# GpSimd issues the last four of head 14's block transfers, and two high halves of head 15 stand ahead of the last output weights' on ScalarE

## Chip, cores and metric

One Trainium2 chip, all 8 of its cores. The metric is the device time in microseconds (us) of the slowest core. Times are medians of several executions. The program holds no transfer between cores: each of the 8 works alone and the slowest one sets the time.

## What is computed

A pre-norm transformer layer in float32: `x` is `(4, 1024, 256)`, 16 heads of 128, causal attention, and beside it a feed-forward branch, both on the normalised input.

```
xn = layernorm(x)
q, k, v = (xn @ W).reshape(b, s, 16, 128) for W in Wq, Wk, Wv
probs = softmax(where(causal, q k^T * 128 ** -0.5, -inf))
attn = (probs @ v).reshape(b, s, 2048) @ Wo
ffn = layernorm(relu(xn @ up_w)**2 @ down_w + (xn @ expert_w) * sum(top2(xn @ gate_w))) * gamma + beta
out = x + attn + ffn
```

## The kernel before

**Tiling.** Core pair `c // 2` takes one of the four sequences. The keys come in 8 tiles of 128, and within each tile a core owns 64 of the queries, so that it has 512 queries in four tiles of 128 (`QT = 4`) against up to 1024 keys. Every product runs as three passes over a high and a low half of each operand (`three`, line 578: low x high, high x low, high x high, in fp32r). ScalarE makes the high half (`hi`, line 753), and VectorE or GpSimd subtracts it from the original to get the low half (`low`, line 504).

**Steps.** The work is a list of steps `(kind, head, part, bank)`: `PROLOGUE`, a `PERIOD` that is repeated for each head, and `EPILOGUE`. In `EPILOGUE` head -1 is head 15, -2 head 14, -3 head 13; weights steps count pairs of heads, so that `("weights", -1, 3, None)` is the last pair's output weights. Each engine walks through the same list and issues what is its own of each step, so the place in the list is the place in every engine's queue. Nothing is reordered behind it. The kinds that matter here:
- `scores`, `exp`: `q k^T`, the mask and the row maximum (VectorE), the exponential (ScalarE).
- `flip`: VectorE transposes the probabilities in blocks of 32x32 (line 999) into `blocks0` (even heads) or `blocks1` (odd heads).
- moving the blocks: 16 transfers for each head (`move`, line 470), from 32 partitions of `blocks` into 32 partitions of `moved0` or `moved1`; together they complete the transposition. SyncE (SP) issues all 16 for the heads 0 to 14. For head 15 SyncE issues the 8 even ones (line 473), and GpSimd the 8 odd ones (line 555, at the step `("moves", -1, 0, None)`). `wait_moved` makes ScalarE's `part` 0 and TensorE's last `pv` of a head wait for all 16.
- `part`: one key tile of the turned probabilities is split, high half by ScalarE out of `moved`, low half by GpSimd up to head 13 and by VectorE for heads 14 and 15 (line 1008). There are three buffers, so part `i` waits for the `pv` three parts earlier. The first two parts of head 15 are turned by TensorE instead (`turn`, line 701), and are split out of PSUM (low half at line 1006).
- `pv`: the product with `v` (six parts by line 578, and the last, `pv` 6, covers two key tiles straight out of `moved`, line 727). `out`: the split of its result (line 1014). `wo`: the product with the output weights, and VectorE's addition to `acc` (line 1029).
- `weights`: the split of the next weights; the high half is `w_hi`, the low half `w_lo` comes from GpSimd. The step `("weights", -1, 3, None)` waits on ScalarE for the end of `("wo", -3, 1)`, which is the last user of the old ones; the next user is `("wo", -2, 0)` of head 14.

**Names in the rows.** `xq_eg_or_moved` is `moved0` (heads 0, 2, ... 14), `down_or_moved` is `moved1`; `blocks_or_down_raw` is `blocks0`, `blocks_or_relu` is `blocks1`; `up_or_pT` holds the halves of the turned probabilities and of `pv`'s result; `v_or_hidden` and `v` are the values; `w_raw_or_others` the raw weights.

Of the kernel before, what the change touches and what calls it, by code (L numbers as in the profile page):

```python
# [17 lines left out]
HEADS, P = 16, 128  # L18
# [17 lines left out]
OUT_BANK = 6  # L36
LAST_BANKS = (1, 0)
TURNED = 2
SMALL_BANK = 2
TAIL = NT - 2  # L40
GROUP = 32
# [64 lines left out]
    ("part", -3, 0, None), ("scores", -1, 0, None), ("v", -1, 1, 3), ("scores", -1, 1, None), ("wo", -4, 0, 5), ("pv", -3, 0, None),  # L106
    ("exp", -1, 0, None), ("part", -3, 1, None), ("part", -3, 2, None), ("scores", -1, 2, None), ("part", -3, 3, None), ("exp", -1, 1, None),
    ("flip", -1, 1, None), ("pv", -3, 1, None), ("scores", -1, 3, None), ("pv", -3, 2, None),
    ("exp", -1, 2, None), ("flip", -1, 2, None), ("pv", -3, 3, None), ("part", -3, 4, None), ("part", -3, 5, None),
    ("exp", -1, 3, None), ("flip", -1, 3, None), ("moves", -1, 0, None), ("v", -1, 2, 4), ("pv", -3, 4, None), ("wo", -4, 1, 0),  # L110
    ("pv", -3, 5, None), ("pv", -3, 6, None), ("out", -3, 0, None), ("part", -2, 0, None), ("part", -2, 1, None), ("v", -1, 3, 1),
    ("part", -2, 2, None), ("turn", -1, 0, 7), ("turn", -1, 1, 5), ("wo", -3, 0, 3), ("part", -2, 3, None), ("pv", -2, 0, None),
# [52 lines left out]
def layer_kernel(nc, x, x_own, w, up_w, down_w, eg_w, causal, gamma, beta, out):  # L165
    with ExitStack() as ctx:  # L166
# [3 lines left out]
        def sem(name):  # L170
            return ctx.enter_context(nc.semaphore(name))
# [76 lines left out]
        s_flip, s_pthi, s_ptlo, s_pv = (sem(n) for n in ("blocks_turned", "pT_hi_made", "pT_lo_made", "pv_done"))  # L248
        s_moved = [sem("blocks_moved0"), sem("blocks_moved1")]
        s_turned = sem("last_head_turned")  # L250
        s_last_by_sp, s_last_by_pool = sem("last_blocks_moved_by_sp"), sem("last_blocks_moved_by_pool")
        s_ptlo_pool = sem("pT_lo_made_by_pool")
        s_othi, s_otlo = sem("oT_hi_made"), sem("oT_lo_made")
        s_wo, s_acc = sem("wo_done"), sem("acc_added")
# [34 lines left out]
            seen = slice(slot_of(1, 1) * GROUP if n == HEADS - 1 else 0, SLOTS * GROUP)  # L289
            return target[:, :, a, seen], source[:, :, b, seen]  # L290

        def wait_last_blocks(engine):

            engine.wait_ge(s_flip, 4 * (HEADS - 1) + 3)
            engine.wait_ge(s_pv, pv_count(HEADS - 3, TAIL))

        def qk_out(h, u, parts):

# [55 lines left out]

        def wait_moved(engine, n):

            if n == HEADS - 1:
                engine.wait_ge(s_last_by_sp, 8 * GROUPS * GROUPS)
                engine.wait_ge(s_last_by_pool, 8 * GROUPS * GROUPS)
            else:  # L360
                engine.wait_ge(s_moved[n % 2], 16 * GROUPS * GROUPS * (n // 2 + 1))

        def qk_count(n, i):

# [73 lines left out]
        def _(sp):  # L438
# [18 lines left out]
            for n in range(HEADS - 1):  # L457

                sp.wait_ge(s_flip, 4 * n + 4)
                if n == 0:  # L460
                    sp.wait_ge(s_ex, QT)
                    sp.wait_ge(s_up, 8)
                    sp.wait_ge(s_qk, 3)
                    wait_own(sp)
                elif n == 1:
                    sp.wait_ge(s_dn, QT)
                else:
                    sp.wait_ge(s_pv, pv_count(n - 2, TAIL))
                for m in range(GROUPS * GROUPS):
                    sp.dma_start(*move(n, m)).then_inc(s_moved[n % 2], 16)  # L470
            wait_last_blocks(sp)
            for m in range(0, GROUPS * GROUPS, 2):
                sp.dma_start(*move(HEADS - 1, m)).then_inc(s_last_by_sp, 16)
            for i in range(1, QT):
                sp.wait_ge(s_acc, 2 * (HEADS - 1) + i)
                if i == 1:
# [6 lines left out]
        def _(pool):  # L483
# [31 lines left out]
            for kind, n, i, where in STEPS:  # L515
# [21 lines left out]
                elif kind == "hid":  # L537
                    j, cols = 4 * n + i, slice(i * 512, (i + 1) * 512)
                    pool.wait_ge(s_hhi, j + 1)
                    low(hid_lo[:, cols], relu[:, 2 + j % 2, :], hid_hi[:, cols]).then_inc(s_hlo, 1)  # L540
                elif kind == "weights":
                    split_low(n, i)
                elif kind == "part" and lo_by_pool(n, i):
                    pool.wait_ge(s_pthi, TAIL * n + i + 1)
                    lo = P * (i // 2)
                    h, l = parts(i, lo)
                    low(by_slot(l), moved_of(n, i), by_slot(h)).then_inc(s_ptlo_pool, 1)
                elif kind == "fin" and n == QT // 2 - 1:

                    pool.wait_ge(s_moments, 4)  # L550
                    deviations(pool, link, slice(0, QT)).then_inc(s_rstd, 1)
                elif kind == "moves":
                    wait_last_blocks(pool)
                    for m in range(1, GROUPS * GROUPS, 2):
                        pool.dma_start(*move(n, m)).then_inc(s_last_by_pool, 16)
                elif kind == "wo" and (n, i) == (HEADS - 1, 0):
                    pool.wait_ge(s_acc, 2 * n - 1)
                    pool.wait_ge(s_scaled, 1)
                    pool.tensor_tensor(acc[:, 0, :], acc[:, 0, :], last_sum, ALU.add).then_inc(s_acc_pool, 1)
                elif kind == "beta":  # L560
                    pool.wait_ge(s_gb, 32)
                    pool.wait_ge(s_xt, QT)
                    for t in range(QT):
                        pool.tensor_tensor(acc[:, t, :], acc[:, t, :], gb[:, 1, :], ALU.add).then_inc(s_beta, 1)
# [527 lines left out]
```

## Time and profile before

| | |
|---|---|
| median of 3 timed executions | 293.74 us (293.05, 293.74, 296.2) |
| profiled execution, its own time | 293.44 us |
| its slowest core's span (core 2) | 291.6 us |
| spans of the 8 cores | 290.3 to 291.6 us |
| TensorE busy on core 2 | 285.2 us, 98% of the span |
| granted clock, mean of each core | 0.997 to 1.000 of full speed |

The time is that of the slowest core, and the profiled execution's time is 1.84 us longer than that core's span from first to last instruction (293.44 - 291.6). Each core has a time axis of its own from its first instruction, so that a moment of one core is compared with another's by its distance from a common event. TensorE's busy time is modelled and counts overlapping matmuls as busy, so its gaps are read from the timeline, not from the share.

### The profile page before, as it was taken

The numbers are of one execution on the slowest core, as the hardware profiler recorded it, in microseconds if no ns is written. First come the engines' busy times: TensorE is split into PE (matmuls) and PEld (weight loads), VectorE is DVE, ScalarE is ACT, GpSimd is POOL, SyncE is SP. The second block draws the span as 40 slices with busy tenths as digits, with TensorE's granted clock in tenths as the row PEclk, the third lists the DMA queues.
The fourth block names the chain that finished last, engine by engine and source line by source line (L and its number), as shares of the span: only waits on it lengthen the run. The fifth ranks groups of instructions, "written<-read, shape, count | busy, mean of one in ns | idle before, by whom it ended". The sixth has DMA issues, their size and how long they took to land.

```text
span 291.6 us, 5476 instructions; the slowest of 8 cores (290.3 to 291.6 us)
## 1 busy us (share of the span) xinstructions
PE 285.2 (98%) x1805; PEld 259.4 (89%) x1805; DVE 219.8 (75%) x491; ACT 187.7 (64%) x392; POOL 172.4 (59%) x192
## 2 busy tenths in 40 slices
PE   7999999999999999999999999999999999999895
PEld 7989998898989898989898998989898989899894
DVE  4894663687789687868787787778776878587694
ACT  2687656547857575767657775858485847577562
POOL 1477829637577957195828683667548553647511
PEclk9999999999999999999999999999999999999999
DMA  6969223606463637263724454374625351515511
GB/s 191 233 168 133 19 73 89 165 0 158 128 155 84 152 91 179 59 146 97 160 84 124 130 137 116 76 178 115 141 67 148 84 134 36 125 42 141 139 30 72
DMA packets 25468, 33.54 MB, mean 115 GB/s; under 512 B 4832, under 2 KB 21856, under 8 KB 25312
## 3 DMA queue, kind: packets, MB, share of 16 engines
q1 hardware_dynamic: 22944, 25.45, 34.2%
q0 software_dynamic: 2496, 7.74, 12.0%
q8 instruction: 15, 0.25, 0.4%
q14 instruction: 13, 0.11, 0.2%
HBM read 12.20 MB, written 0.52 MB: 44 GB/s over the span
## 4 chain that ended last, share of the span: by engine, by line
PE 90%; SPq 4%; DVE 1%; issue 1%; DMA 1%; ACT 1%; DVEq 0%; POOL 0%; POOLq 0%; ACTq 0%
PE ps L578 85%; SPq L470 4%; PE ps L587 2%; PE ps L727 2%; DMA xq_eg_or_moved<-blocks_or_down_raw 1%; PE ps L592 1%; PE ps L604 1%; DVE acc_y L1029 1%; ACT up_or_pT L753 0%; ACT prob_or_up_raw L840 0%; DVE up_or_pT L1008 0%; DVE blocks_or_down_raw L999 0%; DVE up_or_pT L1006 0%; PE ps L596 0%; DVEq L166 0%
## 5 line engine op out<-in xcount | busy, mean ns | idle before, releaser
L504 POOL TENSOR_TENSOR w_lo<-w_raw_or_others,w_hi 128x512 fp32r<-128x512 f32 x32 | 41.6, 1301 | 37.3 <-ACT w_hi L753 37.2
L504 POOL TENSOR_TENSOR up_or_pT<-xq_eg_or_moved,up_or_pT 128x512 fp32r<-128x512 f32 (+2 forms) x42 | 41.9, 1020 | 33.9 <-ACT up_or_pT L753 33.7
L840 ACT ACTIVATE prob_or_up_raw<-ps,neg_max 128x256 f32<-128x256 f32 (+1 forms) x64 | 50.5, 789 | 14.0 <-DVE neg_max L985 13.8
L985 DVE CUSTOM_DVE_ANT_0 ps<-ps,mask 128x256 f32<-128x256 f32 (+1 forms) x64 | 52.3, 836 | 6.2 <-PE ps L578 5.2
L504 POOL TENSOR_TENSOR up_or_pT<-down_or_moved,up_or_pT 128x512 fp32r<-128x512 f32 (+2 forms) x42 | 42.1, 1015 | 18.5 <-ACT up_or_pT L753 18.3
L753 ACT ACTIVATE qk_hi<-ps 128x512 fp32r<-128x512 f32 x48 | 28.3, 596 | 25.6 <-PE ps L578 24.3
L939 DVE TENSOR_TENSOR qk_lo<-ps,qk_hi 128x512 fp32r<-128x512 f32 x32 | 22.1, 690 | 26.1 <-ACT qk_hi L753 26.0
L578 PE MATMUL ps<-w_lo,xT_hi 128*128 128x256 f32 x128 | 37.4, 292 | 0.0
L578 PE MATMUL ps<-xT_hi,w_hi 128*128 128x512 f32 x92 | 36.4, 395 | 0.0
L578 PE MATMUL ps<-w_hi,xT_lo 128*128 128x256 f32 x128 | 36.3, 284 | 0.0
L578 PE MATMUL ps<-xT_hi,w_lo 128*128 128x512 f32 x92 | 36.2, 394 | 0.0
L578 PE MATMUL ps<-xT_lo,w_hi 128*128 128x512 f32 x92 | 36.2, 394 | 0.0
L578 PE MATMUL ps<-w_hi,xT_hi 128*128 128x256 f32 x128 | 36.0, 281 | 0.0
L578 PE MATMUL ps<-qk_hi,qk_lo 128*128 128x512 f32 (+1 forms) x96 | 34.3, 358 | 0.0
L578 PE MATMUL ps<-qk_hi 128*128 128x512 f32 (+1 forms) x96 | 34.2, 357 | 0.0
L578 PE MATMUL ps<-qk_lo,qk_hi 128*128 128x512 f32 (+1 forms) x96 | 34.2, 356 | 0.0
L753 ACT ACTIVATE up_or_pT<-xq_eg_or_moved 128x512 fp32r<-128x512 f32 (+2 forms) x48 | 23.5, 521 | 14.6 <-PE ps L578 11.1
L999 DVE STREAM_TRANSPOSE blocks_or_down_raw<-prob_or_up_raw 128x512 f32<-128x512 f32 (+1 forms) x48 | 27.6, 604 | 6.8 <-ACT prob_or_up_raw L840 5.3
L578 PE MATMUL ps<-up_or_pT,v_or_hidden 128*128 128x256 f32 (+7 forms) x156 | 29.9, 318 | 1.4 <-DVE up_or_pT L1008 0.8
L753 ACT ACTIVATE up_or_pT<-down_or_moved 128x384 fp32r<-128x384 f32 (+2 forms) x46 | 22.4, 517 | 13.1 <-PE ps L578 11.7
L578 PE MATMUL ps<-up_or_pT,v 128*128 128x512 f32 (+5 forms) x144 | 29.7, 326 | 0.0
L999 DVE STREAM_TRANSPOSE blocks_or_relu<-prob_or_up_raw 128x512 f32<-128x512 f32 (+1 forms) x46 | 26.3, 599 | 4.4 <-ACT prob_or_up_raw L840 4.4
(122 smaller groups left out, 647.2 us busy)
## 6 DMA issues: line engine op xcount, KB each, us to landing
xq_eg_or_moved<-blocks_or_down_raw SPq DMA_DIRECT2D x128, 80.0 KB, 2.5
down_or_moved<-blocks_or_relu SPq DMA_DIRECT2D x112, 80.0 KB, 2.1
w_raw_or_others<-w POOLq DMA_DIRECT2D x28, 256.0 KB, 3.8
w_raw_or_others<-w SPq DMA_DIRECT2D x4, 256.0 KB, 7.4
prob_or_up_raw<-up_w SPq DMA_DIRECT2D x2, 512.0 KB, 8.8
blocks_or_down_raw<-down_w SPq DMA_DIRECT2D x1, 1024.0 KB, 5.4
acc_y<-x_own SPq DMA_DIRECT2D x2, 256.0 KB, 3.6
w_raw_or_others<-x SPq DMA_DIRECT2D x2, 256.0 KB, 6.2
```

The costliest lines, as they stand in the source:

```text
L470: sp.dma_start(*move(n, m)).then_inc(s_moved[n % 2], 16)
L504: return pool.tensor_tensor(dst, raw, high.bitcast(F32), ALU.subtract)
L578: mm = pe.matmul(dst, w_parts[a], m_parts[c], start=first and i == 0, stop=final and i == 2)
L587: pe.transpose(bank(0, 0, P), ident[:, :], ident[:, :])
L592: pe.transpose(bank(0, 0, P), ident[:, :], ident[:, :])
L604: mm = pe.transpose(bank(where, (k * len(tiles) + a) * P, P), xn_tile(t)[:, k * P:(k + 1) * P], ident[:, :])
L727: mm = pe.matmul(bank(pieces[-1][0], OWN - queries, queries), v[:, h], moved_of(n, i + a)[:, 0, GROUPS - queries // GROUP:, :], start=Fals ...
L753: return act.activation(dst, src, ACT.Copy, scale=scale)
L840: act.activation(prob_at(i), sc_cols(i), ACT.Exp, bias=neg_max[:, at:at + 1], scale=-1.0, accum_out=prob_sum[:, at:at + 1]).then_inc(s_exp, 1)
L939: ins = dve.tensor_tensor(qk_out(n, i, qk_lo), qk_in(n, i, where), h, ALU.subtract)
L985: dve.tensor_tensor_reduce(out=sc_cols(i), in0=sc_cols(i), in1=mask[:, S - 2 * P * (i + 1):S], scale=1.0, scalar=MASKED, op0=ALU.add, op1= ...
L999: ins = dve.transpose(blocks_of(n, gs, i), keys)
```

## The change

`MOVES_BY_POOL` says for each head which of the 16 transfers GpSimd issues: none for heads 0 to 13, the last four (12 to 15) for head 14, and the eight odd ones for head 15 as before. SyncE issues the others. A new step `("moves", -2, 0, None)` stands in `EPILOGUE` behind head 13's last `part`. `wait_moved` waits for two semaphores for head 14, where it waited for one. The step `("weights", -1, 3, None)` goes from ahead of `("part", -1, 0)` to behind `("part", -1, 1)`.

```diff
+MOVES_BY_POOL = ((),) * (HEADS - 2) + (tuple(range(12, 16)), tuple(range(1, 16, 2)))
...
-    ("exp", -1, 2, None), ("flip", -1, 2, None), ("pv", -3, 3, None), ("part", -3, 4, None), ("part", -3, 5, None),
+    ("exp", -1, 2, None), ("flip", -1, 2, None), ("pv", -3, 3, None), ("part", -3, 4, None), ("part", -3, 5, None), ("moves", -2, 0, None),
...
-    ("part", -1, 0, 7), ("pv", -2, 3, None), ("pv", -2, 4, None), ("part", -1, 1, 5), ("pv", -2, 5, None), ("pv", -2, 6, None),
+    ("part", -1, 0, 7), ("pv", -2, 3, None), ("pv", -2, 4, None), ("part", -1, 1, 5), ("weights", -1, 3, None), ("pv", -2, 5, None), ("pv", -2, 6, None),
...
+        def wait_late_blocks(engine, n):
+
+            engine.wait_ge(s_flip, 4 * n + (3 if n == HEADS - 1 else 4))
+            engine.wait_ge(s_pv, pv_count(n - 2, TAIL))
...
+            by_pool = len(MOVES_BY_POOL[n])
             if n == HEADS - 1:
-                engine.wait_ge(s_last_by_sp, 8 * GROUPS * GROUPS)
-                engine.wait_ge(s_last_by_pool, 8 * GROUPS * GROUPS)
+                engine.wait_ge(s_last_by_sp, 16 * (GROUPS * GROUPS - by_pool))
             else:
-                engine.wait_ge(s_moved[n % 2], 16 * GROUPS * GROUPS * (n // 2 + 1))
+                engine.wait_ge(s_moved[n % 2], 16 * (GROUPS * GROUPS * (n // 2 + 1) - by_pool))
+            if by_pool:
+                engine.wait_ge(s_by_pool[n % 2], 16 * by_pool)
...
                 for m in range(GROUPS * GROUPS):
-                    sp.dma_start(*move(n, m)).then_inc(s_moved[n % 2], 16)
-            wait_last_blocks(sp)
-            for m in range(0, GROUPS * GROUPS, 2):
-                sp.dma_start(*move(HEADS - 1, m)).then_inc(s_last_by_sp, 16)
+                    if m not in MOVES_BY_POOL[n]:
+                        sp.dma_start(*move(n, m)).then_inc(s_moved[n % 2], 16)
+            wait_late_blocks(sp, HEADS - 1)
+            for m in range(GROUPS * GROUPS):
+                if m not in MOVES_BY_POOL[HEADS - 1]:
+                    sp.dma_start(*move(HEADS - 1, m)).then_inc(s_last_by_sp, 16)
...
                 elif kind == "moves":
-                    wait_last_blocks(pool)
-                    for m in range(1, GROUPS * GROUPS, 2):
-                        pool.dma_start(*move(n, m)).then_inc(s_last_by_pool, 16)
+                    wait_late_blocks(pool, n)
+                    for m in MOVES_BY_POOL[n]:
+                        pool.dma_start(*move(n, m)).then_inc(s_by_pool[n % 2], 16)
```

How it moves the queues, at three places. The line numbers of the changed kernel are a few higher: 475 and 479 answer to 470 and 473, 561 to 555, 510 to 504, 759 to 753.

GpSimd, from head 13's last low halves to the end. Before:

```order
L504 TENSOR_TENSOR up_or_pT<-down_or_moved1,up_or_pT 128x384 [waits pT_hi_made] x2
L504 TENSOR_TENSOR up_or_pT<-down_or_moved1,up_or_pT 128x256 [waits pT_hi_made] x2
L555 DMA down_or_moved1<-blocks1_or_relu 32x2x192 [waits pv_done,blocks_turned]
L555 DMA down_or_moved1<-blocks1_or_relu 32x2x192 x7
L504 TENSOR_TENSOR w_lo<-w_raw_or_others,w_hi 128x512 [waits weights_hi3]
L559 TENSOR_TENSOR acc_y<-acc_y,blocks0_or_down_raw 128x256 [waits last_sum_scaled,acc_added]
```

Now:

```order
L510 TENSOR_TENSOR up_or_pT<-down_or_moved1,up_or_pT 128x384 [waits pT_hi_made] x2
L510 TENSOR_TENSOR up_or_pT<-down_or_moved1,up_or_pT 128x256 [waits pT_hi_made] x2
L561 DMA xq_eg_or_moved0<-blocks0_or_down_raw 32x2x320 [waits pv_done,blocks_turned]
L561 DMA xq_eg_or_moved0<-blocks0_or_down_raw 32x2x320 x3
L561 DMA down_or_moved1<-blocks1_or_relu 32x2x192 [waits pv_done,blocks_turned]
L561 DMA down_or_moved1<-blocks1_or_relu 32x2x192 x7
L510 TENSOR_TENSOR w_lo<-w_raw_or_others,w_hi 128x512 [waits weights_hi3]
L565 TENSOR_TENSOR acc_y<-acc_y,blocks0_or_down_raw 128x256 [waits last_sum_scaled,acc_added]
```

Four transfers of head 14 stand between head 13's last low half and head 15's eight transfers.

SyncE, from head 14's transfers to the outputs. Before:

```order
L470 DMA xq_eg_or_moved0<-blocks0_or_down_raw 32x2x320 [waits pv_done,blocks_turned]
L470 DMA xq_eg_or_moved0<-blocks0_or_down_raw 32x2x320 x15
L473 DMA down_or_moved1<-blocks1_or_relu 32x2x192 [waits pv_done,blocks_turned]
L473 DMA down_or_moved1<-blocks1_or_relu 32x2x192 x7
L479 DMA out<-acc_y 128x512 [waits acc_added_by_pool,acc_added]
```

Now:

```order
L475 DMA xq_eg_or_moved0<-blocks0_or_down_raw 32x2x320 [waits pv_done,blocks_turned]
L475 DMA xq_eg_or_moved0<-blocks0_or_down_raw 32x2x320 x11
L479 DMA down_or_moved1<-blocks1_or_relu 32x2x192 [waits pv_done,blocks_turned]
L479 DMA down_or_moved1<-blocks1_or_relu 32x2x192 x7
L485 DMA out<-acc_y 128x512 [waits acc_added_by_pool,acc_added]
```

Head 14's row counts 1 + 11 transfers in place of 1 + 15; head 15's and the outputs' are as they were.

ScalarE, from head 14's last high halves (`up_or_pT<-xq_eg_or_moved0`) over the last output weights' (`w_hi`) and head 15's first two (`up_or_pT<-ps`, x2) to head 14's `out` (`up_or_pT<-ps`) and head 15's part 2. Before:

```order
L753 ACTIVATE up_or_pT<-xq_eg_or_moved0 128x256 [waits pv_done] x2
L753 ACTIVATE w_hi<-w_raw_or_others 128x512 [waits wo_done,weights_loaded3]
L753 ACTIVATE up_or_pT<-ps 128x512 [waits pv_done,last_head_turned] x2
L753 ACTIVATE up_or_pT<-ps 128x512 [waits pv_done]
L753 ACTIVATE up_or_pT<-down_or_moved1 128x384 [waits pv_done,last_blocks_moved_by_pool,last_blocks_moved_by_sp]
```

Now:

```order
L759 ACTIVATE up_or_pT<-xq_eg_or_moved0 128x256 [waits pv_done] x2
L759 ACTIVATE up_or_pT<-ps 128x512 [waits pv_done,last_head_turned] x2
L759 ACTIVATE w_hi<-w_raw_or_others 128x512 [waits wo_done,weights_loaded3]
L759 ACTIVATE up_or_pT<-ps 128x512 [waits pv_done]
L759 ACTIVATE up_or_pT<-down_or_moved1 128x384 [waits pv_done,blocks_moved1_by_pool,last_blocks_moved_by_sp]
```

The two high halves and `w_hi` have changed places. TensorE's and VectorE's queues are in the same order as before.

## Rows read from the trace of the kernel before

**Rows 1.** Page: busy time, share of the span and instructions of each engine.

```profile
PE 285.2 (98%) x1805; PEld 259.4 (89%) x1805; DVE 219.8 (75%) x491; ACT 187.7 (64%) x392; POOL 172.4 (59%) x192
```

**Rows 2.** Span and granted clock of two cores (columns named in the row).

```profile
core 0: 291.3 us, clock 0.999
...
core 2: 291.6 us, clock 1.000
```

**Rows 3.** Chain that ended last, core 2: start us, us, what.

```profile
266.66 2.05 SPq L470
...
271.31 2.92 DMA xq_eg_or_moved<-blocks_or_down_raw
...
274.25 0.64 ACT up_or_pT L753
...
279.80 0.70 DVE up_or_pT L1006
```

**Rows 4.** Timeline of core 2, 259 to 278 us: start us, us, engine, line, tile.

```profile
259.94 11.96 SPq L470 DMA_DIRECT2D xq_eg_or_moved<-blocks_or_down_raw  x16
...
267.99 1.46 POOL L504 TENSOR_TENSOR up_or_pT<-down_or_moved,up_or_pT 128x256 fp32r<-128x256 f32 x2 [0.70 <-ACT up_or_pT L753]
...
271.29 0.57 PE L727 MATMUL ps<-down_or_moved,v_tail_or_eg_raw 128*128 128x128 f32 x4
...
272.00 5.13 SPq L473 DMA_DIRECT2D down_or_moved<-blocks_or_relu  x8
...
272.86 4.28 POOL L555 DMA_DIRECT2D down_or_moved<-blocks_or_relu  x8 [3.41 <-PE ps L727]
...
275.76 2.08 PE L578 MATMUL ps<-up_or_pT,v_or_hidden 128*128 128x512 f32 x9 [0.82 <-DVE up_or_pT L1008]
```

**Rows 5.** Timeline of core 0, 260 to 282 us.

```profile
260.17 11.56 SPq L470 DMA_DIRECT2D xq_eg_or_moved<-blocks_or_down_raw  x16
...
271.51 0.57 PE L727 MATMUL ps<-down_or_moved,v_tail_or_eg_raw 128*128 128x128 f32 x4
...
273.23 1.15 ACT L753 ACTIVATE up_or_pT<-xq_eg_or_moved 128x512 fp32r<-128x512 f32 x2 [0.51 <-DMA xq_eg_or_moved<-blocks_or_down_raw]
...
275.00 1.99 PE L578 MATMUL ps<-up_or_pT,v_or_hidden 128*128 128x512 f32 x9
...
279.78 1.63 PE L578 MATMUL ps<-up_or_pT,v_or_hidden 128*128 128x256 f32 x12 [0.56 <-DVE up_or_pT L1006]
```

**Rows 6.** GpSimd's transfers, core 2: line 555 (ns min/median/max), then idle before line 501's 28.

```profile
L555 POOL DMA_DIRECT2D down_or_moved<-blocks_or_relu x8: 533/538/570, 272.9 to 276.6; - x8
...
DMA to landing us min/median/max: 1.9/2.1/2.3
...
  POOL w_lo L504: 8.3, 28
```

**Rows 7.** Issues by line: KB each and median us to landing.

```profile
xq_eg_or_moved<-blocks_or_down_raw SPq DMA_DIRECT2D x128, 80.0 KB, 2.5
```

**Rows 8.** Timeline of core 2, 278 to 282.2 us.

```profile
278.39 0.72 PE L578 MATMUL ps<-up_or_pT,v_or_hidden 128*128 128x320 f32 x4
...
278.65 0.63 ACT L753 ACTIVATE w_hi<-w_raw_or_others 128x512 fp32r<-128x512 f32 x1 [0.36 <-PE ps L578]
...
278.73 0.87 DVE L1029 SCALAR_TENSOR_TENSOR acc_y<-ps,prob_rcp,acc_y 128x256 f32<-128x256 f32 x2
...
279.19 1.55 ACT L753 ACTIVATE up_or_pT<-ps 128x512 fp32r<-128x512 f32 x3
...
279.36 1.27 POOL L504 TENSOR_TENSOR w_lo<-w_raw_or_others,w_hi 128x512 fp32r<-128x512 f32 x1 [2.23 <-ACT w_hi L753]
...
280.63 1.63 PE L578 MATMUL ps<-up_or_pT,v_or_hidden 128*128 128x256 f32 x12 [0.56 <-DVE up_or_pT L1006]
...
281.00 0.68 DVE L1014 TENSOR_TENSOR up_or_pT<-ps,up_or_pT 128x512 fp32r<-128x512 f32 x1
...
282.10 0.28 PE L578 MATMUL ps<-w_lo,up_or_pT 128*128 128x256 f32 x1
```

More of the change, by code:

```diff
@@ L250, in layer_kernel @@
         s_turned = sem("last_head_turned")
-        s_last_by_sp, s_last_by_pool = sem("last_blocks_moved_by_sp"), sem("last_blocks_moved_by_pool")
+        s_last_by_sp = sem("last_blocks_moved_by_sp")
+        s_by_pool = [sem("blocks_moved0_by_pool"), sem("blocks_moved1_by_pool")]
         s_ptlo_pool = sem("pT_lo_made_by_pool")
@@ L290, in move @@
             return target[:, :, a, seen], source[:, :, b, seen]
-        def wait_last_blocks(engine):
-            engine.wait_ge(s_flip, 4 * (HEADS - 1) + 3)
-            engine.wait_ge(s_pv, pv_count(HEADS - 3, TAIL))
+        def wait_late_blocks(engine, n):
+            engine.wait_ge(s_flip, 4 * n + (3 if n == HEADS - 1 else 4))
+            engine.wait_ge(s_pv, pv_count(n - 2, TAIL))
         def qk_out(h, u, parts):
```

2 rows, old and new, of the table EPILOGUE are left out of this document.

## Prediction

> **What bounds the kernel now.** I read first the page's busy line: TensorE is busy 98% of core 2's span [rows 1], so only a gap in TensorE's queue, or a chain that makes one, is worth anything. The change touches nothing ahead of 259 us, so the question is what ends late between there and the end. Then the spans of the cores: the time is the slowest one's, core 2 with 291.6 us, and core 0 stands 0.3 us behind it with 291.3 [rows 2]. What the change gives core 2 counts only down to core 0's level, and what it costs all cores counts in full.
>
> Next the chain that ended last, on core 2 [rows 3]. It goes through SyncE's issues for head 14 (one of them 2.05 us long), then the last transfer, 2.92 us from its issue at 271.31 to its landing at 274.23, then ScalarE's high half of head 14's part 0, and later through the low half of head 15's part 0 at 279.80. The timeline gives the two waits of TensorE: 0.82 us ahead of head 14's first `pv` at 275.76 [rows 4], and 0.56 us ahead of head 15's first, at 280.63 [rows 8].
>
> Core 0 has no first wait. Measured from the matmuls at line 727 that end head 13, its head 14 begins at 275.00 - 271.51 = 3.49 us [rows 5], core 2's at 275.76 - 271.29 = 4.47 us [rows 4]: the late transfers cost core 2 0.98 us. At head 15's first `pv` the difference is (280.63 - 271.29) - (279.78 - 271.51) = 1.07 us [rows 4, 5, 8]. The landing itself was 2.94 us behind line 727 on core 2 and 1.70 us on core 0 (273.21, where ScalarE's wait of 0.51 us for the transfers ends). From landing to `pv` takes 1.53 us on core 2, so a landing up to 3.49 - 1.53 = 1.96 us behind line 727, or 273.25 on core 2's axis, costs nothing. Core 0 shows that an ordinary landing just fits. The second wait, 0.56 us, is the same on both [rows 5, 8].
>
> **Part one: four of head 14's transfers go to GpSimd.** SyncE loses four issues. 16 took 11.96 us; the 12th began at 266.66 + 2.05 + 0.04 = 268.75 [rows 3, 4], and with 2.5 us to land [rows 7], or even 2.92 [rows 3], it is there by 271.7, 1.5 us before it is needed. SyncE gets nothing else from it: head 15's eight transfers wait for line 727 and began at 272.00, 0.14 us behind its end at 271.86 [rows 4]. So the last landing is GpSimd's.
>
> GpSimd is free at 267.99 + 1.46 = 269.45, and then stood idle until 272.86 [rows 4]. Both its waits (head 14's blocks turned, head 12's last `pv`) are met by then, since SyncE passed the same two at 259.94. Its first issue is not shown before, and I bound it from two sides. The 28 transfers of raw weights, each right behind a subtraction of GpSimd's, began 8.3 / 28 = 0.30 us behind it [rows 6]: 269.75. The first of line 555 began 272.86 - 271.86 = 1.00 us behind the event it waited for [rows 4], where SyncE took 0.14: that gives 270.45. The step between issues is (4.28 - 0.54) / 7 = 0.53 us [rows 4, 6], so the fourth starts 1.60 us behind the first, and it lands 1.9 to 2.3, median 2.1 us, later [rows 6]. Last landing: 269.75 + 1.60 + 2.1 = 273.45, or 274.15. Against 273.25 that is 0.2 us late, or 0.9. I take 0.2: these issues stand right behind a subtraction with their waits long met, as the 28 do, and whatever GpSimd prepares can be done under the 1.46 us of low halves. Both ends stay in the range, with 0.0 for a 1.9 us landing below, and 0.1 more for the larger pieces (80 KB against 48).
>
> The cost falls on every core, the gain on core 2 alone: core 2 goes to 291.6 - 1.07 + 0.2 = 290.7, core 0 to 291.3 + 0.2 = 291.5. The slowest span changes by -0.1 us.
>
> What is queued behind the four: head 15's eight on GpSimd. The four end at 269.75 + 4 x 0.53 = 271.9, before 272.86, so they cost nothing; if the late start holds they end at 272.6, and head 15's landings come up to 0.7 us later, at about 279.3 + 0.7 (272.86 + 4.28 + 2.1 = 279.2). ScalarE wants them only behind the high halves that end at 279.19 + 1.55 = 280.74 [rows 8], so there is cover of 0.8 us. The added wait on a second semaphore stands on ScalarE and TensorE behind one that is there anyway, and I cost it at nothing.
>
> The Trainium skill, "DMA: Bandwidth & Descriptors", under "Issuing engines are not separate DMA queues", says that starting transfers from several engines saves only issue time, usually small beside the transfer. Here the rows differ: 16 issues take 11.96 us, one landing 2.5 [rows 4, 7]. By that rule the change would leave the landing at 274.23 and the time at 293.7.
>
> **Part two: `w_hi` goes behind two high halves.** ScalarE now runs `w_hi` at 278.65 (0.63 us) and then three high halves from 279.19 in 1.55 us [rows 8]. Without `w_hi` ahead, the first of them (head 15's part 0) still has to wait for its buffer, that is for the end of head 14's `pv` 3. Its three matmuls are the first of the four that run from 278.39 to 279.11 [rows 8], so they end at about 279.00, and the high half can start at 279.03 in place of 279.19: 0.16 us earlier, not 0.56. VectorE is free at 278.73 + 0.87 = 279.60, and its low half goes from 279.80 to 279.64 [rows 3, 8]. TensorE goes from 280.63 to 280.47, and its twelve matmuls, which lead up to `wo` of head 14 at 282.10, would end at 281.94.
>
> But that `wo` needs the weights. After two high halves (2 / 3 of 1.55 us, about 1.0) `w_hi` starts at 280.0 and ends at 280.65. GpSimd started 0.08 us behind `w_hi` and took 1.27 us [rows 8], so `w_lo` runs from 280.72 to 282.0, and TensorE can take it 0.13 us later (280.63 - 279.80 - 0.70 is that step from VectorE [rows 3, 8]): 282.12 against 282.10 before. Head 14's `out` is later by 0.4 us on ScalarE and by 0.14 on VectorE, 281.14 to 281.82, still ahead of `w_lo`. So the 0.16 us is earned at head 15's first `pv` and given back at head 14's `wo`: sum 0.0, between -0.16 (the weights are not late) and +0.3 (each slip of the two high halves reaches `w_lo` in full, since GpSimd has nothing to shorten).
>
> **Sum.** -0.1 + 0.0 on the slowest span gives 291.5, and with the 1.84 us around it 293.3 us against the profiled 293.44. The median of the three runs stands 0.30 us above that execution. As one of the three is 296.2, I count half of the 0.30 as the kernel's own and say 293.5 us.
>
> **Rivals.** (a) Slower: GpSimd's first issue comes 1.00 us behind its low half, as at line 555. Then every core is 0.9 us late, those that had been in time too: 291.3 + 0.9 = 292.2, 0.6 more than before, 294.1 us. It decides from the point where the first issue is more than 0.4 us behind 269.45: at 0.30 us core 0 stands at 291.5, 0.1 under the slowest span of before, and each further tenth costs a tenth. For it speaks the only row of this kind of transfer, against it that GpSimd was idle ahead of that one and won't be here.
> The Trainium skill, in the same page under "Specifications", gives about 1 us to the first byte from GpSimd and 0.6 us from SyncE. The 1.00 us of line 555 agrees, the 0.30 of the weights' does not; by that page alone each of the four would be 0.4 us later than SyncE's, an estimate of 293.7.
> (b) Part two gives its whole wait of 0.56 us back, if the buffer is free earlier than I read it and the weights are not late: 291.5 - 0.5, 293.0 us.
> (c) `w_lo` is later than I compute and TensorE waits for GpSimd by 0.3 to 0.5 us more: 293.9 us. For it speaks that nothing lies between `w_lo`'s end and its need.
> (d) The change does not take away what was late. Core 2's last transfer took 2.92 us against a median of 2.5 [rows 3, 7] and some issues are long there; if that strikes GpSimd's four as well, one core of eight is late as before: 293.7 us.
>
> **Chances.** Forecast 0.50, (a) 0.22, (b) 0.08, (c) 0.08, (d) 0.12. The range reaches from (b) with a run like the fastest of before, 292.7, to (a) with the spread of the runs, 294.6. About 1%, 2.9 us, is what a measurement of this kernel can tell from no change. The two waits that the change is about add up to 1.4 us, so no case reaches 1% down, and (a) with (c) is 1.0 us up: faster 0.01, same 0.96, slower 0.03, the last for mechanisms that I have not thought of.
>
> **What the changed profile would show.** Right: SyncE's row of head 14 has 12 issues and ends near 269.4; GpSimd's four begin near 269.75 and are done by 272.0; ScalarE's wait for a transfer ends near 273.4 on all cores, core 2 is no longer alone; TensorE's wait ahead of head 15's first `pv` falls to about 0.4 us and one of about 0.15 us, released by GpSimd's `w_lo`, appears ahead of head 14's `wo`. Wrong: a first issue of GpSimd past 270.2 and waits of 0.5 us and more ahead of head 14's first `pv` on all cores, or no wait for `w_lo`, or a change ahead of 259 us, which nothing here explains.

## Result and profile after

The changed kernel takes 294.89 us (median of 22 runs), the kernel before on the same chip 293.60 us (22 runs). The ratio is 1.0037, with a 95% interval of 1.0023 to 1.0051: slower by 0.4%, 0.7 to 1.5 us, where 293.5 us and a gain of 0.1 us on the slowest span had been forecast. The median is 0.3 us above the upper end of the range, 294.6. The profiled run took 295.05 us. The medians count every execution, each ratio only those in which no core had an unusually low granted TensorE clock; e11, e12 and e13 ran on a chip on which four cores show a slightly lower one in every kernel, and are compared with the kernel before on that chip alone.

The page's busy line and the spans of the cores, which answer to [rows 1, 2]:

```profile
PE 285.8 (97%) x1805; PEld 258.8 (88%) x1805; DVE 220.1 (75%) x491; ACT 187.5 (64%) x392; POOL 174.5 (60%) x196
```

```profile
core 0: 292.4 us, clock 0.997
...
core 4: 293.2 us, clock 0.998
...
core 7: 291.8 us, clock 1.000
```

Before, core 2 stood out by 0.3 us with 291.6; now all eight lie between 291.8 and 293.2. The loss is on every core. Core 4 is the slowest. Its timeline around head 14's transfers answers to [rows 4, 5] (start us, us, engine, line, tile; line 475 was 470, 561 was 555, 733 was 727, 759 was 753, 584 was 578):

```profile
260.82 9.52 SPq L475 DMA_DIRECT2D xq_eg_or_moved<-blocks_or_down_raw  x12
...
268.86 1.46 POOL L510 TENSOR_TENSOR up_or_pT<-down_or_moved,up_or_pT 128x256 fp32r<-128x256 f32 x2 [0.70 <-ACT up_or_pT L759]
...
270.51 2.17 POOL L561 DMA_DIRECT2D xq_eg_or_moved<-blocks_or_down_raw  x4 [0.18 <-DVE blocks_or_relu L1005]
...
272.16 0.57 PE L733 MATMUL ps<-down_or_moved,v_tail_or_eg_raw 128*128 128x128 f32 x4
...
273.35 4.21 POOL L561 DMA_DIRECT2D down_or_moved<-blocks_or_relu  x8 [0.67 <-PE ps L733]
...
275.36 1.15 ACT L759 ACTIVATE up_or_pT<-xq_eg_or_moved 128x512 fp32r<-128x512 f32 x2 [1.99 <-DMA xq_eg_or_moved<-blocks_or_down_raw]
...
276.86 2.06 PE L584 MATMUL ps<-up_or_pT,v_or_hidden 128*128 128x512 f32 x9 [1.05 <-DVE up_or_pT L1014]
```

GpSimd's four issues are in place early: the first stands 0.19 us behind its low halves (270.51 against 268.86 + 1.46), the fourth 0.02 us ahead of line 733. But ScalarE waits 1.99 us for a transfer, and head 14's first `pv` is 4.70 us behind line 733, where core 0 of before had 3.49 and core 2 4.47 [rows 4, 5]. The chain that ended last names the piece, which answers to [rows 3]:

```profile
270.51 1.64 POOL xq_eg_or_moved L561 x3
272.14 3.15 DMA xq_eg_or_moved<-blocks_or_down_raw
...
275.36 0.64 ACT up_or_pT L759
```

The fourth transfer took 3.15 us from its issue to its landing. The first three took 1.97 to 2.00. The rows of line 561 on that core answer to [rows 6]; their landing row counts all 12 transfers of the line, head 14's four and head 15's eight:

```profile
L561 POOL DMA_DIRECT2D xq_eg_or_moved<-blocks_or_down_raw x4: 533/546/567, 270.5 to 272.1; - x4
...
DMA to landing us min/median/max: 1.9/2.0/3.1
```

For part two, the stretch that answers to [rows 8]:

```profile
280.18 1.09 ACT L759 ACTIVATE up_or_pT<-ps 128x512 fp32r<-128x512 f32 x2 [0.80 <-PE ps L584]
...
281.15 0.63 ACT L759 ACTIVATE w_hi<-w_raw_or_others 128x512 fp32r<-128x512 f32 x1
...
281.65 1.63 PE L584 MATMUL ps<-up_or_pT,v_or_hidden 128*128 128x256 f32 x12 [0.48 <-DVE up_or_pT L1012]
...
281.87 1.29 POOL L510 TENSOR_TENSOR w_lo<-w_raw_or_others,w_hi 128x512 fp32r<-128x512 f32 x1 [4.31 <-ACT w_hi L759]
...
283.27 0.19 PEld L584 LDWEIGHTS ps<-w_lo,up_or_pT 128*128 128x128 f32 x1 [0.20 <-issue]
283.30 0.36 PE L584 MATMUL ps<-w_lo,up_or_pT 128*128 128x256 f32 x1
```

The wait ahead of head 15's first `pv` fell from 0.56 to 0.48 us. `w_lo` ends at 283.16, TensorE's matmul with it starts at 283.30, and `wo` is 1.65 us behind head 15's first `pv` where it was 1.47 [rows 8].

**A measure that leaves the rest out.** What comes ahead of 258 us shifts a core by 1 us and more from run to run. So one stretch is read in all traces: from the start of the four matmuls that end head 13 (line 727, now 733) to the start of those that end head 15. Before, it is 13.57 to 13.60 us on seven cores and 14.65 on core 2. Mean over the eight cores (lowest and highest), worked out from their timelines, above 13.59 us, the mean of those seven:

```
kernel                                stretch            GpSimd's last of head 14 lands after
changed kernel                        +1.19 (1.00, 1.46)  2.7 to 3.1 us
part one alone (e1)                   +0.98 (0.81, 1.33)  2.7 to 3.2
part two alone (e2)                   +0.17 (0.15, 0.18)  none
three by GpSimd (e3)                   0.00 (-0.02, 0.01) 1.9 to 2.0 (the third)
four, spread (e4)                      0.00 (-0.01, 0.01) 1.9 to 2.0, but 0.14 us ahead of the stretch
SyncE holds back (e5)                 +0.88 (0.75, 1.08)  2.6 to 2.9
GpSimd holds back (e6; e9)            +0.90; +0.88        2.6 to 3.2; 2.7 to 2.9
the same, both parts (e10)            +1.14 (0.98, 1.48)  2.6 to 3.2
w_hi between two high halves (e7)     +0.15 (0.13, 0.16)  none
12 memsets, part one (e11)            +0.10 (0.08, 0.12)  1.9 to 2.0
12 memsets, both parts (e14)          +0.28 (0.24, 0.33)  1.9 to 2.0
```

### The profile page after: what moved, and what is told of

It reads as the page before. It is cut to its first block, busy times and chain, and to the rows that moved or that the text cites. A ratio compares the mean times of both kernels' runs of the same rounds, so it can differ in the third digit from the quotient of the medians.

```text
span 293.2 us, 5477 instructions; the slowest of 8 cores (291.8 to 293.2 us)
## 1 busy us (share of the span) xinstructions
PE 285.8 (97%) x1805; PEld 258.8 (88%) x1805; DVE 220.1 (75%) x491; ACT 187.5 (64%) x392; POOL 174.5 (60%) x196
## 4 chain that ended last, share of the span: by engine, by line
PE 89%; DMA 4%; DVE 2%; issue 1%; ACT 1%; SPq 1%; POOL 1%; DVEq 0%; ACTq 0%
PE ps L584 86%; DMA w_raw_or_others<-x 3%; PE ps L733 2%; DMA xq_eg_or_moved<-blocks_or_down_raw 1%; DVE acc_y L1035 1%; POOL xq_eg_or_moved L561 1%; PE ps L610 0%; DVE stats L889 0%; ACT up_or_pT L759 0%; DVE up_or_pT L1014 0%; SPq L444 0%; DVE up_or_pT L1012 0%; SPq L449 0%; ACT w_raw_or_others L806 0%; DVE blocks_or_relu L1005 0%
```

## Experiments

The fourth landing and part two could both make the loss. The trace's DMA records had something on the landing. Two queues in the profile's list carry instructions, not data:

```profile
q8 instruction: 15, 0.25, 0.4%
q14 instruction: 13, 0.11, 0.2%
```

GpSimd's 80 KB transfers go out as 16 packets of 5120 bytes. Fifteen of the fourth's had begun by 273.49 us on core 4; the last began at 274.02, and an 8 KB packet of q14, begun at 273.72, ended at 274.02. It is so on all eight cores:

```
changed kernel   q14's 8 KB packet ends   last 5120-byte packet begins   the one before it
core 0           273.130                  273.126                        0.48 earlier
core 2           273.944                  273.941                        0.51
core 4           274.022                  274.019                        0.53
core 7           272.916                  272.912                        0.41
```

Theory A: this instruction packet stands on one of the 16 DMA engines, and the last packet of the fourth transfer is queued behind it. (The trace does not name the DMA engine of a packet; that the two share one is inferred from the times.) Theory B: GpSimd's last transfer of such a row is slow by itself. Theory C: part two makes the loss. Theory D: head 15's first transfers, which SyncE issues from 272.81 on, crowd the fourth.

**e1, e2: each part alone.** e1 puts `("weights", -1, 3, None)` back behind `("wo", -3, 1, 2)`; e2 sets

```
-MOVES_BY_POOL = ((),) * (HEADS - 2) + (tuple(range(12, 16)), tuple(range(1, 16, 2)))
+MOVES_BY_POOL = ((),) * (HEADS - 2) + ((), tuple(range(1, 16, 2)))
```

and drops the step `("moves", -2, 0, None)`.

> Part one alone: GpSimd issues the last four of head 14's transfers, w_hi stands where it stood before. If the late landing makes the loss (theories A and B), the wait of 0.6 to 1.0 us ahead of head 14's first pv is there on all cores as in the changed kernel and the time is 294.6 to 294.9 us; TensorE's wait ahead of head 15's first pv is back at 0.56 us. If the later w_lo makes it (theory C), the time is that of the kernel before, 293.5.

> Part two alone: SyncE issues all 16 of head 14's transfers, w_hi stands behind two high halves of head 15. Theories A and B: no core but one waits ahead of head 14's first pv; head 15's first pv is 0.1 us earlier and head 14's wo 0.1 to 0.2 us later in its place, so 293.6 to 293.8 us. Theory C: 294.6 us and more.

Beside 293.25 us for the kernel before, e1 took 294.26 (ratio 1.0035, 1.0021 to 1.0048) and e2 293.36 (1.0006, 0.9995 to 1.0018). Both came out 0.2 to 0.3 us below the ranges expected of them. Part one makes nearly all of the loss, and C falls. Part two costs 0.17 us of the stretch, on all cores alike. Core 0 of e2 shows how:

```profile
277.55 1.08 ACT L759 ACTIVATE up_or_pT<-ps 128x512 fp32r<-128x512 f32 x2 [0.79 <-PE ps L584]
...
279.02 1.64 PE L584 MATMUL ps<-up_or_pT,v_or_hidden 128*128 128x256 f32 x12 [0.48 <-DVE up_or_pT L1012]
...
279.23 1.29 POOL L510 TENSOR_TENSOR w_lo<-w_raw_or_others,w_hi 128x512 fp32r<-128x512 f32 x1 [2.54 <-ACT w_hi L759]
...
280.64 0.19 PEld L584 LDWEIGHTS ps<-w_lo,up_or_pT 128*128 128x128 f32 x1 [0.18 <-issue]
```

0.08 us is won at the first `pv`; the first weights of `wo` then stand idle 0.18 us, until `w_lo` is there.

**e3, e4: three transfers, and four spread out.** e3 has `tuple(range(13, 16))` for head 14. e4 has steps `("moves", -2, 1, (12, 13))` behind `("part", -3, 0, None)`, `("moves", -2, 2, (14,))` behind `("part", -3, 3, None)`, and `(15,)` at the old place. Both leave part two out.

> Part one with three transfers by GpSimd in place of four, 13 by SyncE. Theory A (one packet of GpSimd's last transfer is queued on a DMA engine behind the 8 KB instruction transfer that starts within 0.4 us of head 15's first issue): the third transfer, issued 0.54 us earlier than the fourth, has its packets out before that, lands 2.0 to 2.2 us after its issue, and the wait ahead of head 14's first pv is 0.2 us at most: 293.4 us. Theory B (the last transfer of such a row by GpSimd takes 3 us to land, whatever stands beside it): landing 3.0 us after issue, wait of 0.3 to 0.5 us on all cores: 294.2 us.

> Part one, with GpSimd's four spread over its idle times: two after the low half of head 13's part 0, one after that of part 3, the last where the four stand now. Then only one is issued at 270.5 and is there by 272.6 (A) or 273.6 (B). Theory A: no wait ahead of head 14's first pv on any core, and core 2's loss of before is gone: 293.3 us, if the low halves of head 13 that come behind the early issues, 0.1 to 0.5 us late, find cover in front of TensorE. Theory B: 0.3 us late, 293.9 us. Slower than 294 if head 13's pv waits for its low halves.

e3 took 293.55 us (ratio 1.0005, 0.9995 to 1.0015), e4 293.67 (1.0012, 1.0002 to 1.0022), both beside 293.25. In e3 the third lands 1.9 to 2.0 us after its issue, and no core has a wait ahead of head 14's first `pv`:

```profile
269.89 1.64 POOL L561 DMA_DIRECT2D xq_eg_or_moved<-blocks_or_down_raw  x3 [0.18 <-DVE blocks_or_relu L1005]
...
273.03 1.15 ACT L759 ACTIVATE up_or_pT<-xq_eg_or_moved 128x512 fp32r<-128x512 f32 x2 [0.27 <-DMA xq_eg_or_moved<-blocks_or_down_raw]
...
275.04 1.99 PE L584 MATMUL ps<-up_or_pT,v_or_hidden 128*128 128x512 f32 x9
```

Its last packet on core 4 began at 272.40, 0.29 us ahead of the 8 KB packet (272.69). That is what A says; for a row of three, B is not what happens. Whether a row of four ends late for a reason of its own is left to e11. e4 has no wait there either, but TensorE waits for a low half of head 13 that GpSimd now makes later (0.14 to 0.16 us of the distance from head 12's end to head 13's, on all cores):

```profile
262.44 1.12 POOL L561 DMA_DIRECT2D xq_eg_or_moved<-blocks_or_down_raw  x2
263.58 3.23 POOL L510 TENSOR_TENSOR up_or_pT<-down_or_moved,up_or_pT 128x512 fp32r<-128x512 f32 x3
...
264.94 0.50 PEld L584 LDWEIGHTS ps<-up_or_pT,v 128*128 128x128 f32 x3 [0.23 <-POOL up_or_pT L510]
```

Neither is faster than the kernel before: the late landing of core 2 that they take away is there in one of its eight cores in that one execution, and in none of the eight of e2, which issues head 14's as before.

**e5, e6: hold back one engine's transfers of head 15.** e5 gives SyncE, e6 gives GpSimd a wait more ahead of head 15's issues:

```
 wait_late_blocks(...)
+engine.wait_ge(s_by_pool[0], 16 * len(MOVES_BY_POOL[HEADS - 2]))
```

> Part one alone, and SyncE holds its eight transfers of head 15 back until GpSimd's four of head 14 have landed. It tells theory A (the fourth queues behind the 8 KB instruction transfer) from theory D (it shares the DMA engines with head 15's first transfers, which SyncE issues from the end of head 13's last matmuls on). A: the fourth still lands 2.7 to 3.2 us after its issue, TensorE waits 0.6 us and more ahead of head 14's first pv. D: it lands after 2.1 to 2.2 us and the wait is 0.1 us at most. Head 15's blocks come some 2 us later, which makes the kernel slower than the changed one; its time is not the point.

> Part one alone, and GpSimd holds its own eight transfers of head 15 back until its four of head 14 have landed; SyncE's start as before. Theory A: the instruction transfer goes with GpSimd's next issue, so it comes behind the landing; the fourth lands 2.1 to 2.3 us after its issue, the wait ahead of head 14's first pv is 0.2 us at most, head 15's are 0.5 us later under cover of 0.8, and the time is 293.2 to 293.6 us against 294.3 for part one alone. Theory D, or a fetch that GpSimd makes while it waits: 2.7 us and more to land, 294.3 us or above.

e5 took 294.38 us in one run beside 293.27, the fourth landed after 2.7 us on core 4, and all cores wait ahead of `pv` by 0.5 us or more: D falls. e6 took 294.62 us (ratio 1.0041, 1.0028 to 1.0055). The fourth lands after 2.7 us on core 0 and 3.2 on core 4, and the 8 KB packet still comes before GpSimd's next issue. So A as I had put it, with the packet tied to GpSimd's next issue, missed by 1.0 us. The row of GpSimd's wait shows that it stood still meanwhile:

```profile
274.49 4.22 POOL L563 DMA_DIRECT2D down_or_moved<-blocks_or_relu  x8 [2.82 <-DMA xq_eg_or_moved<-blocks_or_down_raw]
```

**e7: `w_hi` between the two high halves.** SyncE issues all 16; the step goes behind `("part", -1, 0, 7)`.

> SyncE issues all 16 of head 14's; w_hi stands between the first and the second high half of head 15. If part two costs its 0.17 us because w_lo is late, that loss goes: w_lo ends 0.5 us earlier than with two high halves ahead. But the second high half is then 0.5 us later, and head 15's second pv, 0.82 us behind the first, would wait for its low half: 0.1 to 0.3 us. I expect a wait of TensorE inside the twelve matmuls, none ahead of head 14's wo, and 293.3 to 293.5 us: no order of these three makes up what ScalarE has to do there.

293.37 us beside 293.27 (ratio 1.0001, 0.9991 to 1.0011), stretch +0.15. The wait has gone from `w_lo` to the second low half, as expected:

```profile
279.69 1.87 PE L584 MATMUL ps<-up_or_pT,v_or_hidden 128*128 128x256 f32 x12 [0.48 <-DVE up_or_pT L1012]
...
280.60 0.75 PEld L584 LDWEIGHTS ps<-up_or_pT,v_or_hidden 128*128 128x128 f32 x6 [0.17 <-DVE up_or_pT L1012]
```

Three operations of ScalarE are wanted at once there, and each order leaves one late.

**e9, e10: GpSimd waits for its own four first.** The added wait of e6 now stands ahead of `wait_late_blocks(pool, n)`; e9 without part two, e10 with both parts.

> Part one alone; GpSimd waits for the landing of its own four first, and only then for head 13's last matmuls. In all runs so far the 8 KB instruction transfer began 0.6 to 1.1 us behind the end of these matmuls, also where GpSimd then stood at a further wait, and not where three or four issues had passed; so it seems to go with GpSimd's passing of that wait. Theory A with this trigger: the transfer now comes behind the landing, the fourth lands 2.0 to 2.3 us after its issue, the wait ahead of head 14's first pv is 0.2 us at most on all cores, and the time is 293.2 to 293.6 us. If the fetch goes by something else (time, or the number of transfers) or the late landing has another cause, the fourth still takes 2.7 us and more, and the time is 294.3 us or above.

> The changed kernel, both parts, with the same order of GpSimd's waits. Theory A: only the 0.17 us of part two is left, 293.4 to 293.7 us. Otherwise 294.5 us and more.

294.17 us (ratio 1.0030, 1.0018 to 1.0042) and 294.65 (1.0045, 1.0029 to 1.0061), beside 293.47. Both expectations missed. On core 0 of e9 the chain has the fourth at 2.66 us and the 8 KB packet at 272.06, while GpSimd was waiting from 271.45 on:

```profile
270.92 2.66 DMA xq_eg_or_moved<-blocks_or_down_raw
```

So the packet is not tied to GpSimd's next issue nor to its passing of a wait. But the coincidence held: in the six kernels so far that issue four in one row (the changed one, e1, e5, e6, e9, e10), the last 5120-byte packet began within 0.004 us of the end of an 8 KB instruction packet on 48 of 48 cores. So the question is whose instructions these are. On all 48 cores this packet begins when VectorE has begun 569 or 570 of its 609 instructions; others of q14 begin at its 442nd (or 443rd), 313th to 315th and 187th to 189th, steps of about 128, and 8 KB in steps of 128 would be 64 bytes for each instruction. (The number of packets decides nothing, because six more of 8 KB come before the first instruction.)

**e11, e14: the same four issues, with VectorE's instructions counted on.** 12 memsets of one column are added at VectorE's start, where it waits for data; e11 with part one alone, e14 with both parts.

```
+            for i in range(12):
+                dve.memset(spare[:, i:i + 1], 0.0)
             dve.memset(root_bias[:, 0:1], EPS * LN_SCALE).then_inc(s_bias, 1)
```

> Part one alone, with 12 memsets of one column each (59 ns) added to VectorE at its start, where it is idle. In every run so far the 8 KB instruction transfer in question begins when VectorE stands at its 569th or 570th instruction, whatever GpSimd does, and 128 instructions of 64 bytes are 8 KB: theory A is now that it brings VectorE's next instructions. Then it comes 12 instructions of VectorE earlier, near 267 us, where nothing late is under way: the fourth transfer lands 2.0 to 2.3 us after its issue, TensorE's wait ahead of head 14's first pv is 0.2 us at most on all cores, and the time is 293.3 to 293.6 us. Theory B (four of GpSimd's in a row end late for a reason of their own): waits of 0.6 to 1.1 us and 294.3 us as in part one alone.

> The changed kernel, both parts, with the 12 memsets on VectorE. Theory A: the fourth of GpSimd's transfers lands 2.0 to 2.2 us after its issue; left are 0.1 us of late landing and the 0.17 us of part two, so 0.2 to 0.4 us above the kernel before (293.5 to 293.7 where that takes 293.3), against 1.3 us for the changed kernel. Theory B: 1.3 us as before.

The 8 KB packet moved away, to VectorE's 570th instruction in the new count, which is 12 earlier in the program, 268.1 to 268.5 us on cores 4 to 7 of e11. The packets at 313 to 315 and 442 nearly kept their counts too (316 to 318 and 443 to 445), while q14's other packets stayed at their place in the program: one that began 0.1 to 0.6 us behind GpSimd's first issue of the four, at VectorE's 563rd instruction, now begins at the 575th. The fourth transfer landed after 1.93 to 1.98 us on all 16 cores of e11 and e14. Core 5 of e11, where the fourth starts at 271.38 + 2.17 - 0.54 = 273.01 and ScalarE, which waits for it, at 275.05:

```profile
271.38 2.17 POOL L562 DMA_DIRECT2D xq_eg_or_moved<-blocks_or_down_raw  x4 [0.18 <-DVE blocks_or_relu L1008]
273.03 0.57 PE L734 MATMUL ps<-down_or_moved,v_tail_or_eg_raw 128*128 128x128 f32 x4
...
275.05 1.16 ACT L760 ACTIVATE up_or_pT<-xq_eg_or_moved 128x512 fp32r<-128x512 f32 x2 [0.81 <-DMA xq_eg_or_moved<-blocks_or_down_raw]
```

The stretch fell from +0.98 to +0.10 us, with all eight cores between 13.67 and 13.71 us. B falls. e11 took 297.56 us where the kernel before took 297.21 (ratio 0.9995, 0.9979 to 1.0012), against 1.0035 for part one without the memsets; the two intervals do not meet, though the chips differ. e14 took 293.84 us beside 293.32 (ratio 1.0023, 1.0014 to 1.0031), stretch +0.28 where the changed kernel has +1.19. The difference of 0.91 us is the late landing. By the medians e14 is 0.52 us above the kernel before, 0.24 more than its stretch accounts for and 0.1 more than expected; where that lies I have not found.

**e12: bring the packet back onto three.** e3 with 2 memsets.

> Three transfers by GpSimd, the version that had no late landing, with 2 such memsets added. Theory A: the instruction transfer comes two instructions of VectorE earlier, 0.5 to 1.0 us, and now meets the last packets of the third, which were out 0.3 us before it began: the third lands 2.5 to 3.1 us after its issue on some or all cores, TensorE waits there 0.1 to 0.6 us, and the time rises to 293.7 to 294.1 us. Theory B: 2.2 us, no wait, 293.4 us.

297.54 us beside 297.21 (ratio 0.9995, 0.9977 to 1.0013), third landing 1.9 to 2.0 us, stretch 0.00. This decides nothing: the packet did not come earlier; it began at VectorE's 571st or 572nd instruction, the same place of the program as without the memsets. So the count alone does not set the moment to within two instructions.

**e13: TensorE's instructions.** `WARM_UP = 42` in place of 26 in the kernel before.

> The kernel before, with 16 more warm-up transposes of TensorE (32 of its instructions, where it waits for data in any case). On every core SyncE has one long issue among head 14's 16 (1.3 to 2.5 us against 0.6), and a 16 KB instruction transfer of 1.1 to 2.0 us begins with it. If this transfer brings TensorE's next 256 instructions and SyncE's issue waits for it, both come some 32 instructions, about 2 us, earlier, and stay together. If the long issue has a cause of its own on SyncE, it stays at 266 to 267 us. Time as before, 293.2 to 293.6 us, 0.3 more if the transposes at the start come into the way.

297.96 us beside 297.21 (ratio 1.0027, 0.9999 to 1.0056). The 16 KB packet came 6.3 to 7.9 us ahead of line 733 on four cores of eight and 4.5 to 4.7 on the other four. That does not show that it moved: without the transposes it comes 5.8 us and more ahead on one core of the kernel before, on three of e7 and on four of e14 as well, though nowhere more than 6.9, where three cores of e13 have 7.4 to 7.9. On all eight SyncE's long issue began within 0.5 us of the packet. Together they stay; what sets the moment is open.

**e15: the kernel before with the 12 memsets**, the version that might beat both.

> The kernel before, SyncE issuing all 16 of head 14's, with the 12 memsets. In the first profile one core of eight had a late last transfer, whose last packet went out only after two 8 KB instruction transfers had begun. If VectorE's of the two took part in that, this version has one chance less for it, and gains 0.0 to 0.1 us in the mean, less than a measurement tells; it is the version that could beat both kernels. I expect no difference that can be told: 293.2 to 293.5 us.

293.30 us beside 293.32 (ratio 1.0004, 0.9995 to 1.0013). No difference, and no late landing on any core.

## Why the prediction was wrong

**The step that failed is the landing of GpSimd's fourth transfer**: "it lands 1.9 to 2.3, median 2.1 us, later". It took 2.7 to 3.15 us in the changed kernel and 2.6 to 3.2 in the five kernels that repeat the row. The bounds were taken from eight transfers of line 555, and none of those stood where VectorE's instruction packet is fetched. By the prediction's own sum the cost was 0.2 us on every core; the runs gave 0.10 us with the packet moved away and 0.98 with it.

**How the lateness is made up.** On every core only the last of the transfer's 16 packets is held back. In the 48 late cases it begins 1.60 to 1.96 us behind the issue, against 1.34 to 1.42 in e3, e11 and e14: that is the queueing of theory A, 0.2 to 0.6 us. The landing then stands 0.6 to 0.8 us behind the packet's end where it is 0.3 to 0.4 otherwise, and the packet itself can take 0.5 us in place of 0.25. So between a third and two thirds of the 0.6 to 1.3 us comes after the packet has begun. It goes away with the instruction packet, but why it takes so long is not shown.

**A comparison that was missing.** The prediction measured the new row against core 2, the late one, and core 0. On the seven cores that were in time, SyncE's last issue stood 0.4 to 1.2 us ahead of line 727 and landed 0.9 to 1.7 us behind it, and core 0 was the latest of them. GpSimd's fourth issue stands 0.01 to 0.02 us ahead of line 733 on every core. So the change brought the last issue forward on one core and put it back on seven, to where even an undisturbed landing costs 0.1 us (e11).

**Right, point by point.** SyncE's row of head 14 has 12 issues (ending at 270.34 on core 4, late there by one issue of 2.5 us; it never has the last landing). The two waits are met when GpSimd comes to them; its first issue stands 0.19 us behind the low halves where 0.30 was taken, and the step is 0.54 us where 0.53 was. Head 15's eight issues are not delayed by the four. **Nearly right:** the bound on the landing. In e3 it comes 1.4 to 1.5 us behind line 733 and costs nothing; in e11 it comes 1.92 to 1.95 behind, inside the 1.96 that was to be free, and costs 0.1. At head 14's first `pv` itself 0.03 us at most is lost there, and the rest comes later in the stretch. That the sum's 0.2 us comes near the 0.10 measured is therefore in part luck: the landing was 0.2 us earlier than its 2.16 behind line 727, and the bound 0.1 too generous.

**Part two** was costed at 0.0 us, from -0.16 to +0.3, and costs 0.17 of the stretch. The high half starts 0.09 us earlier, not 0.16, so the first `pv` gains 0.08; `w_lo` is as late as computed, and 0.18 us are waited for it. Both signs of it that the prediction named are in the trace. (The row at 278.39 in [rows 8], which the prediction calls "the four", is a group of nine matmuls that the view's window cuts; the three that it uses do end at about 279.00.)

**Rivals.** (a) has the outcome, all cores late by about a microsecond, with a time of 294.1 against 294.89, but its condition, a first issue 1.00 us behind the low halves, did not come: the gap was 0.19. What I named as the sign of it, a wait of 0.5 us and more on all cores, was right, and its cause wrong. (d), a late landing that strikes GpSimd's four, had the nearest mechanism, but I let it strike one core in eight with 0.12; it strikes all eight, because the instruction packet comes at the same place of every core's program. (b) did not happen, (c) would be 0.3 to 0.5 us and is 0.17.

The Trainium skill, "DMA: Bandwidth & Descriptors" under "Issuing engines are not separate DMA queues", says that transfers started by different engines run on the same 16 DMA engines, and that only issue time is saved. By that rule 293.7 us, no gain and no loss, was to be expected. The gain did fail: e3 takes the late landing away and is no faster. The loss fits the shared engines, since what the fourth transfer met is a packet of another queue; its size is not in the sum of 293.7. The Trainium skill, in the same page under "Specifications", has about 1 us to the first byte from GpSimd and 0.6 from SyncE. Here GpSimd's first packet of the four begins 1.10 to 1.15 us behind the start of the issue, which agrees, and SyncE's first of head 14 after 1.19 to 1.25 us, which does not; SyncE's last of head 14 landed after 2.07 to 2.10 us on the seven cores of before that were in time, GpSimd's first three after 1.97 to 2.03. The 2.5 us of [rows 7] is the median over eight heads, whose transfers stand in rows of 16, and the 1.00 us of line 555 that the prediction set beside that figure lies ahead of an issue, not behind it.

What stays open: which instruction of VectorE lets the fetch start (the shift of two did nothing, the shift of twelve all), why the last packet's landing is slow even once it has begun, and whether core 2's late landing of before had the same cause. Its last packet went out at 273.35, when both 8 KB packets of that core had begun (272.70 and 272.95), and it alone of the eight did; that is a coincidence seen once.

## What to carry to other kernels

Where a transfer's landing is needed within some tenths of a microsecond, its bounds have to be read at the same place of the program, since the spread of landings elsewhere (1.9 to 2.3 us) says nothing of what else is under way there. Compare the new place of a transfer with the old one on every core, not only on the one that was late. List the instruction queues' packets beside the last data packet: one that ends where the other begins, on all cores, is a cause to test, and a few idle instructions at an engine's start are a cheap test. Spreading a row of issues over queues pays only where the last landing is what is waited for and is in time on the others; one core's late landing in one profile is a weak ground for a change that costs every core.

## What the runs showed of the hardware that I had not expected

With an instruction fetch of 8 KB (0.3 to 0.7 us) under way as a transfer's packets went out, one packet of sixteen was held back until the fetch ended, and the whole transfer landed 0.6 to 1.3 us late, on 48 cores of 48; with the fetch elsewhere, on none of 32 (e3, e11, e12, e14).

A 16 KB instruction packet comes 15 times, each time TensorE has run through another 170 to 330 of its 3850 instructions, 253 in the mean. SyncE's issues take 0.585 or 0.597 us, but between 60 us and the end 514 of 13040 in seven kernels (before, changed, e1, e2, e3, e9, e13) took over 0.9 us, up to 2.5, and 397 of these overlap such a packet, against 410 of the 12526 short ones. The long issue ends 0.2 to 0.4 us behind the packet. The 2.05 us of [rows 3] is one of them (packet 266.71 to 268.33). It shows as a slow issue on an engine that has nothing to do with TensorE.
